# Feed-forward jobs in another order, with five places for the states of tiles

## The edit

The job list is reordered. The third cycle of tile 1 now comes directly after that of tile 0, the first cycles of tiles 4 to 7 follow one another, and the third cycles of tiles 2 and 3 stand behind the first and the second cycles of tiles 4 to 7. The jobs of the second and third cycles of tiles 4 to 7 keep their order among themselves. Tiles' states get five places: tile 4 has one of its own, and tiles 5, 6 and 7 take those of tiles 0, 1 and 2. The units of tiles 4 to 7 move from steps 8 to 15 to steps 5 to 12. The buffers `yz`, `y_next` and `turns` grow by a quarter.

```diff
--- before.py
+++ after.py
@@ -226,15 +226,16 @@
             HALF = TILE // 2
 
 
-            order = [(0, 0), (1, 0), (2, 0), (3, 0), (0, 1), (1, 1), (2, 1), (3, 1), (0, 2), (4, 0), (1, 2), (5, 0),
-                     (2, 2), (6, 0), (3, 2), (7, 0), (4, 1), (5, 1), (6, 1), (7, 1), (4, 2), (5, 2), (6, 2), (7, 2)]
+            order = [(0, 0), (1, 0), (2, 0), (3, 0), (0, 1), (1, 1), (2, 1), (3, 1), (0, 2), (1, 2), (4, 0), (5, 0),
+                     (6, 0), (7, 0), (2, 2), (4, 1), (5, 1), (6, 1), (7, 1), (3, 2), (4, 2), (5, 2), (6, 2), (7, 2)]
+            SLOTS = 5
             JOBS = len(order)
             assert sorted(order) == [(t, c) for t in range(TILES) for c in range(CYCLES)]
 
 
             units_at = {-1: [(0, 0), (1, 0)], 0: [(0, 1), (2, 0)], 1: [(1, 1), (3, 0)], 2: [(2, 1)], 3: [(3, 1)],
-                        8: [(4, 0)], 9: [(4, 1)], 10: [(5, 0)], 11: [(5, 1)], 12: [(6, 0)], 13: [(6, 1)],
-                        14: [(7, 0)], 15: [(7, 1)]}
+                        5: [(4, 0)], 6: [(4, 1)], 8: [(5, 0)], 9: [(5, 1), (6, 0)], 10: [(6, 1)],
+                        11: [(7, 0)], 12: [(7, 1)]}
             unit_order = [u for n in sorted(units_at) for u in units_at[n]]
 
 
@@ -263,7 +264,7 @@
                 return rotated.index((tile, c)) + 1
 
             def slot(tile):
-                return tile % TILES_B
+                return tile % SLOTS
 
             def source(blk):
 
@@ -271,9 +272,9 @@
 
             with ExitStack() as scope:
                 w1_neg = sb(name + "_w1_neg", [P, D1], F32, scope)
-                yz = sb(name + "_yz", [P, TILES_B, 2, MCH, TILE], F32, scope)
-
-                y_next = sb(name + "_y_next", [P, TILES_B, MCH, TILE], F32, scope)
+                yz = sb(name + "_yz", [P, SLOTS, 2, MCH, TILE], F32, scope)
+
+                y_next = sb(name + "_y_next", [P, SLOTS, MCH, TILE], F32, scope)
                 c_now = sb(name + "_c_now", [P, TILE], F32, scope)
                 c_times = sb(name + "_c_times", [P, MCH, TILE], F32, scope)
                 act1 = sb(name + "_act1", [P, MCH, TILE], F32, scope)
@@ -285,7 +286,7 @@
                 c_tok = sb(name + "_c_tok", [P, CYCLES, BLK_T], F32, scope)
 
                 pair_tok = sb(name + "_pair_tok", [P, 2, BLK_T], F32, scope)
-                turns = sb(name + "_turns", [P, TILES_B, 4, BLK_T], F32, scope)
+                turns = sb(name + "_turns", [P, SLOTS, 4, BLK_T], F32, scope)
                 turn_tok = sb(name + "_turn_tok", [P, 4, BLK_T], F32, scope)
                 gains = sb(name + "_gains", [P, 2, 5, BLK_T], F32, scope)
                 shifted = sb(name + "_shifted", [P, BLK_T, DM], F32, scope)
@@ -341,7 +342,7 @@
 
                 def xn_tok(tile):
 
-                    return y_next[:, 2 + tile % 2, :, :].rearrange("p m (i c) -> p (m i) c", c=DM)
+                    return y_next[:, 3 + tile % 2, :, :].rearrange("p m (i c) -> p (m i) c", c=DM)
 
                 def wide(row):
                     return row.unsqueeze(1).broadcast_to([P, MCH, TILE])
@@ -491,9 +492,9 @@
 
                         def keep_unit(tile, which):
                             u = unit_order.index((tile, which))
-                            if tile >= TILES_B:
-
-                                act.wait_ge(y_done, y_count(tile - TILES_B, 1))
+                            if tile >= SLOTS:
+
+                                act.wait_ge(y_done, y_count(tile - SLOTS, 1))
                             for m_ch in range(MCH):
                                 act.wait_ge(unit_done, MCH * u + m_ch + 1)
                                 nc.scalar.activation(yz[:, slot(tile), which, m_ch, :], ps1[:, m_ch, :], ACT.Copy)\
@@ -668,10 +669,10 @@
                             moved = mark(nc.vector.tensor_tensor(c_times[:, :, :], z, wide(c_now[:, :]), ALU.mult))
                             dve.wait_ge(inner, moved)
                             if c == 0:
-                                if tile in (2, 3):
+                                if tile in (3, 4):
                                     dve.wait_ge(xn_turned, 2 * TILES)
-                                if tile >= TILES_B:
-                                    dve.wait_ge(gelu1_done, MCH * (order.index((tile - TILES_B, 2)) + 1))
+                                if tile >= SLOTS:
+                                    dve.wait_ge(gelu1_done, MCH * (order.index((tile - SLOTS, 2)) + 1))
                                 nc.vector.tensor_tensor(new, y, c_times[:, :, :], ALU.add).then_inc(y_done, 1)
 
                                 dve.wait_ge(y_done, i)
```

## The computation

```python
gf = global_net(x.mean(axis=1))            # one value per sequence
out = x                                    # x is the layernorm of the input
for _ in range(3):                         # three cycles
    h = gelu(out @ w1 + b1)                # 256 -> 256
    h = gelu(h @ w2 + b2)                  # 256 -> 128
    h = gelu(h @ w3 + b3)                  # 128 -> 64
    tf = sigmoid(h @ w4 + b4)              # 64 -> 1
    coupling = 0.1 + r * (0.7 * gf + 0.3 * tf - 0.5) * 2
    out = out + coupling * twist(out)
x = x_in + 0.5 * out
```

## Baseline

| | before |
|---|---|
| median of three runs | 1280.29 us |
| profiled execution | 1281.49 us |
| its span | 1279.6 us |
| TensorE busy | 1111.4 us, 87% |
| VectorE busy | 797.0 us, 62% |
| ScalarE busy | 709.5 us, 55% |
| GpSimd busy | 233.3 us, 18% |

### Profiler output for the unedited kernel

One profiled execution on the slowest core, in us unless ns is written; L12 is line 12 of the kernel. 1 busy time (PEld: TensorE's weight loads), 2 busy tenths in 40 slices (PEclk: granted clock), 3 DMA queues, 4 the chain that ended last, 5 costly groups with the idle time before them and its releaser, 6 DMA issues. The chain is left out here.

```text
span 1279.6 us, 42798 instructions
## 1 busy us (share of the span) xinstructions
PE 1111.4 (87%) x18238; PEld 761.0 (59%) x18238; DVE 797.0 (62%) x1878; ACT 709.5 (55%) x1450; POOL 233.3 (18%) x278
## 2 busy tenths in 40 slices
PE   5999855895899999999999799999999998699984
PEld 3454423342577777777777577777777776445442
DVE  6386887463456666666666556656656664339586
ACT  4677865253444554554544544554554553577787
POOL 3100000002322322322322322322322320000000
PEclk9999887797789999999999889999999998799987
DMA  6000000143000000000000000000000000000011
GB/s 196 1 1 1 2 0 1 33 146 101 10 20 12 12 20 12 12 20 12 12 20 11 11 19 11 12 20 12 12 19 12 12 12 3 0 1 1 17 50 66
DMA packets 38458, 30.20 MB, mean 24 GB/s; under 512 B 8064, under 2 KB 34048, under 8 KB 38272
## 3 DMA queue, kind: packets, MB, share of 16 engines
q1 hardware_dynamic: 33664, 19.10, 5.0%
q10 hardware_dynamic: 4608, 8.39, 2.2%
HBM read 14.64 MB, written 12.58 MB: 21 GB/s over the span
## 5 line engine op out<-in xcount | busy, mean ns | idle before, releaser
L2026 DVE TENSOR_TENSOR feats<-pair,gmask 128x1024 f32<-128x1024 f32 x120 | 147.0, 1225 | 132.8 <-PE pair L1624 132.2
L1877 ACT ACTIVATE probs<-pair 128x1024 f32<-128x1024 f32 x120 | 122.3, 1019 | 68.1 <-PE pair L1702 68.1
L2006 DVE TENSOR_REDUCE neg_max<-pair 128x4 bf16<-128x640 f32 (+1 forms) x128 | 104.2, 814 | 78.7 <-PE pair L1576 71.9
L434 PE MATMUL ffn_ps<-ffn_act,packed 128*128 128x512 f32 x192 | 100.8, 650 | 0.0
L396 PE MATMUL ffn_ps<-xn_ch,packed 128*128 128x512 f32 x192 | 93.1, 608 | 0.0
L1624 PE MATMUL pair<-qf_high,kf_high 32*128 32x128 f16 x992 | 91.8, 218 | 0.7 <-ACT kf_tok L1859 0.7
L1624 PE MATMUL pair<-qf_high,kf_low 32*128 32x128 f16 x992 | 91.7, 217 | 0.0
L1624 PE MATMUL pair<-qf_low,kf_high 32*128 32x128 f16 x992 | 91.7, 217 | 0.0
L1845 ACT ACTIVATE q_tok<-q_tok 128x256 f32<-128x256 f32 x32 | 13.4, 418 | 138.1 <-DVE q_tok L1965 138.1
L1692 PE MATMUL pair<-stair_own_r,stair_own_l 128*128 128x256 bf16 x256 | 65.0, 284 | 27.7 <-ACT probs L1877 19.4
L1837 ACT ACTIVATE k_lowhigh<-k,low_rows 128x512 f16<-128x512 f32 x32 | 23.1, 722 | 96.5 <-DVE k L1951 96.5
(11 more groups left out here) (278 smaller groups left out, 3088.7 us busy)
## 6 DMA issues: line engine op xcount, KB each, us to landing
log_k<-logs_sb SPq DMA_DIRECT2D x8, 1024.0 KB, 5.4
log_blk<-log_k ACTq DMA_DIRECT2D x32, 256.0 KB, 2.7
x_tok<-L_attn_x_dram SPq DMA_DIRECT2D x8, 512.0 KB, 8.3
out_dram<-ffn_finals SPq DMA_DIRECT2D x8, 512.0 KB, 2.8
qkv_rows<-L_attn_Wqkv_w_dram SPq DMA_DIRECT2D x1, 768.0 KB, 4.9
packed<-ffn_packed_dram SPq DMA_DIRECT2D x1, 581.5 KB, 4.9
stair_own_r<-max_rows SPq DMA_DIRECT2D x32, 4.0 KB, 2.0
stair_prev_r<-max_rows SPq DMA_DIRECT2D x32, 4.0 KB, 2.0
```

The lines of the kernel that those rows point to most:

```text
L434: nc.tensor.matmul(ps2[:, :], w2[:, k, :], act1[:, k, :], start=(k == 0), stop=(k == MCH - 1)).then_inc(l2_done, 1)
L1877: nc.scalar.activation(probs[:, g, :, :, :].rearrange("p h s q -> p (h s q)"), src.rearrange("p h s q -> p (h s q)"), ACT.Exp)\
L2006: nc.vector.tensor_reduce(neg_max[:, GS * half:GS * (half + 1), ROWS * rows:ROWS * (rows + 1)] .rearrange("p g b -> p b g"), pairs[Q_PAIR[ ...
L2026: m = nc.vector.tensor_tensor(feats[:, g, :, :, :].rearrange("p h s q -> p h (s q)"), src.rearrange("p h s q -> p h (s q)"), flat(gmask[:, ...
```

## On the chip

Run time went up by 0.71%.

The changed kernel takes 1289.32 us (median of four runs, 1288.28 to 1292.01), against 1279.62 us of the kernel before in the same comparison: a ratio of 1.0071 with a 95% interval of 1.0038 to 1.0104. It is slower, by 9.7 us between the two medians.

The account below looks back on a forecast made before the run. In the second block TensorE was taken as the limit while units run, VectorE as tighter near the end. About 1 us for the last rotation and 4.5 us for tile 3's closing gave 11 us over both blocks: 1291 us, range 1278 to 1302.

Parts of the forecast that it names:

- its two terms: Per feed-forward block: last second-cycle rotation about 1 us later, and 4.5 us for tile 3's closing standing in the way.
- the last unit would end at about 1210 us: Second feed-forward block: units end three steps earlier, the last at about 1210 us instead of 1221.2.
- VectorE couldn't use the early units: Tile 4's first rotation comes only at step 13, so four first-cycle rotations of 5.45 us follow all units, where two did.
- about 1 us per block: Tile 7's second-cycle rotation, the last one, was to come about 1 us later than before.
- 10.9 us more rotations: VectorE work added behind the last unit: four first-cycle rotations there instead of two, each 5.45 us.
- the 4.5 us: Tile 3's closing: its 3.2 us ScalarE shift in step 23 precedes the last second gelu, which releases the four closing shifts.
- The sum of 5.5 us for each block: Later last rotation and tile 3's closing together, about 5.5 us for each feed-forward block, 11 us for both.
- the predicted 1291 us: Forecast time of the whole changed kernel, slower, range 1278 to 1302 us; chance 0.62 for slower by over 0.5%.
- The way to the other side: Fifth step between second and third cycles cuts VectorE's gate waits; about 5 us gained per block, 1270 us; faster: chance 0.18.

## Looking back

### Why the prediction was right about the direction and near the size, and wrong about its two terms

The main cause is the early place of the units of tiles 4 to 7. TensorE runs them in the order of the program, so all eight of them, at 3.43 us each, come ahead of step 13, in which the gate of tile 4's first cycle is formed. VectorE can't rotate that tile before, works for only 17.4 of 40 us meanwhile, and then needs 40.9 us in the second block, nearly without a pause, from tile 4's first rotation to the last second-cycle rotation, behind which the closing of the last tiles follows. With the same order of jobs and the same five places, but the eight units spread over steps 8 to 15, that chain of 40.9 us starts 9.5 us sooner (8.6 us in the first block) and the kernel takes 1274.3 us instead of 1289.3. With the old order of jobs and early units it takes 1287.8 us, with the old order and the old steps 1281.0 us. So early units cost 6.8 us with the old order and 15.0 us with the new one, while the new order by itself gains 6.7 us with spread units. With early ones it costs 1.6 us, but the single runs of those two kernels overlap (1284.0 to 1290.6 and 1288.3 to 1292.0 us). In the kernel with spread units the eight units also run in another order among themselves, the first unit of each of the four tiles ahead of the second ones; what this does by itself was not tested.

Point by point:

- That the last unit would end at about 1210 us on the clock of the kernel before was right. It ended at 1213.2 us; less the 3.4 us by which the block started later, that is 1209.8.
- That VectorE couldn't use the early units, and that four instead of two first-cycle rotations would lie behind the last of them, was right, and the runs with other places of the units show that this is where the time went. But only about 1 us per block was put on it, as the delay of the last second-cycle rotation, and that was too little: 1.8 us in the second block and 3.5 us in the first. Nor does the 1 us follow from what was added up: 10.9 us more rotations behind a last unit that ends 11.2 us sooner come to 0.3 us less. What the sum left out, by the timelines, is a closing: those of tiles 0, 1 and 2 now lie on VectorE between the last unit and the last rotation, where those of tiles 2 and 3 did. One takes 2.2 us, and 3.6 us with its statistics in the first block, which fits the two delays; no run isolates it.
- The step that failed most is the 4.5 us, of 5.5 us per block, put on the closing of tile 3 as a cost of its own. From the last rotation to tile 4's shift it took 4.57 us before and 7.52 us after in the second block, 4.57 and 6.57 us in the first, so 3.0 and 2.0 us more and not 4.5. Of the 3.0 us, 1.3 us are a wait of the last job's first gelu for a second layer on TensorE, so that 1.6 us are left for tile 3's shift. Nor is it a term that could be taken away by itself here: with tile 3's third cycle moved ahead of the second cycles of tiles 4 to 7 the kernel took 1293.9 us. The same coupling, closing and statistics of tile 3 then stood in VectorE's full stretch, ahead of the last rotation, which came 3.3 and 5.1 us later in the two blocks. With spread units, where the last rotation doesn't set the closing, tile 3's third cycle was not moved, so what it costs there stays open.
- The sum of 5.5 us for each block measured 4.76 and 5.73 us, since the two misses have opposite signs. That the predicted 1291 us lies only 1.7 us above the measured 1289.3 is in part luck: besides the two misses, the unchanged attention was 2.3 us shorter in the trace after.
- The way to the other side, that a fifth step between a tile's second and third cycle would shorten VectorE's wait for gates, came true in part and paid nothing here: that wait fell by 3.8 us, the wait for shifts rose by 4.0 us and that for the gates of third cycles by 5.4 us. With the units spread out the wait for gates falls further, from 16.5 to 3.8 us, and the kernel takes 4.8 us less than before, about half of the 10 us that this way would have given.

The Trainium skill's page "PSUM — Partial Sum Buffer", section "Engine vs sequencer instructions", says that the queues of ScalarE and VectorE are strict first-in first-out and that matmuls start and complete in program order. This case's traces agree: with the units spread out, and so three of them fewer ahead of step 13, its rotation came 9.5 us sooner in the second block and 8.6 us in the first.

The Trainium skill's page "Perfetto Trace Analysis", section "Optimization Strategy", says that where the most contended engine changes over time, interleaving the regimes can help. This case's runs agree: moving TensorE's units ahead of VectorE's rotations cost 6.8 us with the old order of jobs, and with the units spread out among the rotations the new order took 1274.3 us instead of 1289.3.

### What to carry to other kernels

Work of the full engine that is moved ahead is also put in front of everything that the other engines wait for from it. So the sum is to be made at the first release that moves back (here the gate of step 13, by three units of 3.43 us), and then along the queue of the engine that becomes full (here 40.9 us of rotations and closings), and not by the idle time that the earlier work fills. At the end of that queue another engine may hold the next step: with the units spread out the first gelu of the last job starts 4.4 us behind VectorE's last rotation, so 9.5 us gained on VectorE were worth 6.4 us at the closing. Two terms on one full engine's queue are not added as if each could be removed alone: moving one of them may only move the wait.

### What the runs showed that was not expected

VectorE's chain, once it is full, repeats to 0.01 us with the units early and with the units spread out: 40.88 and 40.89 us in the second block. In the first block the same stretch takes 43.74 us in both kernels (from 132.46 to 176.20 us and from 123.90 to 167.64 us), longer by 2.86 us, about the two statistics groups of 1.41 us that belong to the two tiles closed in it. The unchanged attention between the blocks, by contrast, took from 895.6 to 900.7 us in the six traces, so a difference of 2 us between two traces as wholes says nothing, where the blocks taken from their own starts can be compared to within a microsecond: in the six traces the first rotation, which lies behind the same code, starts 44.1 to 44.9 us into the second block.
